# Routed feed-forward layer: five late tiles by one-hot products in place of four, pick 3 of the second half added by VectorE, zeros queued later

### Which function is being tuned?

```python
h = x @ W.T + scaled_low_rank(x)                 # adapter of each batch row
probs = softmax(h @ router_w.T)
top_vals, top_idx = top_k(probs, 4)
top_vals = top_vals / top_vals.sum(-1)
y = einsum('eni,eih->enh', silu(h @ w_gate) * (h @ w_up), w_down)   # 16 experts
routed = sum of top_vals * y over the 4 chosen experts
shared = silu(h @ sh_gate) * (h @ sh_up) @ sh_down
out = x + routed + sigmoid(h @ sh_gate_w) * shared
```

### What was edited?

Tiles 27 to 31 are late in place of 28 to 31. Their high and low parts now lie on the first slots of the ring `hs`, which are free by then. Pick 3 is added by the identity product for the first half only, and by VectorE for the second; the load of pick 3's second half moves behind those of picks 0 and 1. The first three transfers of zeros wait for 2, 3 and 8 transposed tiles in place of the last shared product, 4 and 8.

```diff
-    EARLY = TILES - 4
+    CLEAR_AT = (2, 3, 8)
+    EARLY = TILES - 5
...
-            sp.wait_ge(up_ready, NH * SHARED)
             for c, (a, b) in enumerate(CLEAR):
-                if c:
-                    sp.wait_ge(tr_ready, TPH * c)
+                sp.wait_ge(tr_ready, CLEAR_AT[c])
                 sp.dma_start(y[:, a:b, :], zeros[:].unsqueeze(1).to_broadcast([P, b - a, D])).then_inc(y_zero[c], 16)
...
-            for h, k in ((0, 0), (0, 1), (0, 3), (0, 2), (1, 3), (1, 0), (1, 1)):
+            for h, k in ((0, 0), (0, 1), (0, 3), (0, 2), (1, 0), (1, 1), (1, 3)):
...
@@ ScalarE
+                if v == SEGS - 2:
+                    for i in range(TILES - EARLY - 4):
+                        high_late(i)
+            high_late(TILES - EARLY - 4)
             high_innerT(SEGS - 1)
-            for i in range(1, TILES - EARLY):
+            for i in range(TILES - EARLY - 3, TILES - EARLY):
                 high_late(i)
...
@@ VectorE
                 if v == SEGS - 1:
-                    low_late(0)
+                    for i in range(TILES - EARLY - 3):
+                        low_late(i)
...
             low_innerT(SEGS - 1)
-            for i in range(1, TILES - EARLY - 2):
-                low_late(i)
+            low_late(TILES - EARLY - 3)
             sum_seg(SEGS - 1)
             low_late(TILES - EARLY - 2)
...
             low_late(TILES - EARLY - 1)
             add_picks(0, 1)
             add_picks(0, 2)
+            add_picks(1, 0)
             for b in range(2):
                 add_late(0, b).then_inc(summed, 1)
-            add_picks(1, 0)
             add_picks(1, 1)
+            add_picks(1, 3)
             add_late(1, 0)
             step(add_late(1, 1))
...
@@ TensorE
-                    nc.tensor.matmul(dst, hot, late_lo[:, i, :], start=False, stop=False, skip_group_check=True)
+                    mm = nc.tensor.matmul(dst, hot, late_lo[:, i, :], start=False,
+                                          stop=h == 1 and i == TILES - EARLY - 1, skip_group_check=True)
+                    if h == 1 and i == TILES - EARLY - 1 and j % 2:
+                        mm.then_inc(late_ready, 1)
...
             for h in range(NH):
                 for i in range(1 - h, TILES - EARLY):
                     combine(i, h)
-                add_last_pick(h)
+                if h == 0:
+                    add_last_pick()
```

More of the change, by code:

```diff
@@ L159, in adaln_moe_ffn @@
             dn_short = sb("dn_short", [P, D], F32R, at=early)
+        with ExitStack() as last:
+            late_hi = sb("late_hi", [P, TILES - EARLY, D], F32R, at=last)
+            late_lo = sb("late_lo", [P, TILES - EARLY, D], F32R, at=last)
         hs = sb("hs", [P, RING, KD, P])
@@ L255, in adaln_moe_ffn @@
         late_hot = sb("late_hot", [P, TILES - EARLY, NT, P], F32R)
-        late_hi = sb("late_hi", [P, TILES - EARLY, D], F32R)
-        late_lo = sb("late_lo", [P, TILES - EARLY, D], F32R)
         late_token = sb("late_token", [P, TILES - EARLY])
@@ L817, in high_innerT, with high_late @@
                                      innerT_ps[v % 2][:, 0:2 * P], ACT.Copy).then_inc(innerT_hi_done, 1)
+            def high_late(i):
+                act.wait_ge(y_done, last_seg(EARLY + i) + 1)
+                nc.scalar.activation(late_hi[:, i, :], y[:, (EARLY + i) % RING, :], ACT.Copy).then_inc(late_hi_done, 1)
             keep_tile(1)
@@ L1602, in combine, with add_last_pick @@
                                      skip_group_check=True)
-                    nc.tensor.matmul(dst, hot, late_lo[:, i, :], start=False, stop=False, skip_group_check=True)
-            def add_last_pick(h):
-                pe.wait_ge(picks_in[h][TOP_K - 1], 16)
+                    mm = nc.tensor.matmul(dst, hot, late_lo[:, i, :], start=False,
+                                          stop=h == 1 and i == TILES - EARLY - 1, skip_group_check=True)
+                    if h == 1 and i == TILES - EARLY - 1 and j % 2:
+                        mm.then_inc(late_ready, 1)
+            def add_last_pick():
+                pe.wait_ge(picks_in[0][TOP_K - 1], 16)
                 for j in range(TPH):
-                    mm = nc.tensor.matmul(late_ps[h][j // 2][:, j % 2 * D:(j % 2 + 1) * D], ident[:],
-                                          pick_sb[TOP_K - 1][:, h * TPH + j, :], start=False, stop=True,
+                    mm = nc.tensor.matmul(late_ps[0][j // 2][:, j % 2 * D:(j % 2 + 1) * D], ident[:],
+                                          pick_sb[TOP_K - 1][:, j, :], start=False, stop=True,
                                           skip_group_check=True)
```

### What does the profiler show before the change?

The page is one execution under the profiler, slowest core; times in us unless marked ns, Lnnn a source line. Parts: engine busy times, 40 slices in busy tenths (PEclk is TensorE's granted clock), DMA queues, the critical chain, the costliest instruction groups (busy, mean ns, idle before and its releaser), DMA issues.

```text
span 197.3 us, 4013 instructions
## 1 busy us (share of the span) xinstructions
PE 189.0 (96%) x1107; PEld 152.7 (77%) x1107; DVE 135.6 (69%) x402; ACT 105.0 (53%) x270; POOL 91.1 (46%) x117
## 2 busy tenths in 40 slices
PE   6899999999999999999999999999999999999990
PEld 6777779988888887678877778877777877778880
DVE  0458233687889987988898485655669656657774
ACT  2437677625465266777877656555553544444000
POOL 6000411152440057988898927777656635430000
PEclk9999999999999999999999999999999999999997
DMA  5999999999999936646433933454432221127982
GB/s 147 239 375 316 345 339 280 228 204 201 339 99 271 379 104 200 213 139 203 144 86 77 213 116 107 134 159 157 143 135 83 80 81 56 55 81 245 377 338 108
DMA packets 30736, 37.48 MB, mean 190 GB/s; under 512 B 4713, under 2 KB 26106, under 8 KB 30458
## 3 DMA queue, kind: packets, MB, share of 16 engines
q1 hardware_dynamic: 26210, 27.89, 49.7%
q0 software_dynamic: 3024, 8.98, 15.4%
q10 hardware_dynamic: 1480, 0.34, 0.8%
HBM read 23.04 MB, written 9.98 MB: 167 GB/s over the span
## 4 chain that ended last, share of the span: by engine, by line
PE 26%; SPq 18%; DMA 18%; POOL 14%; issue 13%; DVE 8%; DVEq 0%; ACT 0%; POOLq 0%
PE gate_ps L1529 14%; POOL picks L583 12%; SPq L457 10%; DMA down_short<-in_L_ffn_w_down_dram 9%; PE acc L1569 7%; DMA pick_sb<-picks 5%; DVE lane_hot L1004 3%; PE up_ps L1505 3%; SPq L461 2%; DMA rows<-h_rows,slot_token 2%; POOL rows L572 2%; PE acc L1539 1%; SPq L497 1%; DVE up_ps L939 1%; DMA picks<-y,slot_dest 1%
## 5 line engine op out<-in xcount | busy, mean ns | idle before, releaser
L1529 PE MATMUL gate_ps<-routed_gu,hg 128*128 x188 | 63.6, 461 | 0.0
L572 POOL DMA_INDIRECT rows<-h_rows,slot_token x32 | 31.8, 995 | 19.1 <-DVE slot_token L1023 11.5
L1529 PEld LDWEIGHTS gate_ps<-routed_gu,hg 128*128 128x128 f32 x188 | 32.2, 190 | 10.3 <-issue 0.2
L583 POOL DMA_INDIRECT picks<-y,slot_dest x28 | 28.6, 1021 | 22.7 <-DVE y L1160 20.3
L1160 DVE SCALAR_TENSOR_TENSOR y<-acc,weights,y 128x256 f32 x47 | 22.6, 480 | 10.2 <-PE acc L1569 4.1
L809 ACT ACTIVATE r_silu<-gate_ps 128x176 f32<-128x176 f32 x47 | 14.8, 316 | 27.5 <-PE gate_ps L1529 27.3
L1118 DVE TENSOR_TENSOR r_inner<-gate_ps,r_silu 128x112 f32<-128x112 f32 x47 | 12.8, 273 | 18.6 <-ACT r_silu L809 18.5
L545 POOL TENSOR_TENSOR shared_gu_lo<-shared_gu,gu_hi 128x256 fp32r<-128x256 f32 x10 | 7.1, 736 | 34.1 <-ACT gu_hi L642 34.1
L749 ACT ACTIVATE hg<-hs 128x256 f32 x47 | 19.4, 412 | 5.2 <-PE gate_ps L1529 1.9
L1128 DVE TENSOR_TENSOR innerT_lo<-acc,innerT_hi 128x256 fp32r<-128x256 f32 x47 | 19.5, 415 | 0.0
L816 ACT ACTIVATE innerT_hi<-acc 128x256 fp32r<-128x256 f32 x47 | 18.1, 384 | 1.2 <-PE acc L1540 1.1
(11 more groups left out here) (223 smaller groups left out, 431.0 us busy)
## 6 DMA issues: line engine op xcount, KB each, us to landing
picks<-zeros SPq DMA_DIRECT2D x1, 4096.0 KB, 21.2
pick_sb<-picks SPq DMA_DIRECT2D x7, 512.0 KB, 7.0
routed_gu<-in_L_ffn_w_gate_dram SPq DMA_DIRECT2D x8, 352.0 KB, 5.1
routed_gu<-in_L_ffn_w_up_dram SPq DMA_DIRECT2D x8, 352.0 KB, 6.3
down_short<-in_L_ffn_w_down_dram SPq DMA_DIRECT2D x2, 1024.0 KB, 19.3
y<-zeros SPq DMA_DIRECT2D x2, 1024.0 KB, 5.3
down_w<-in_L_ffn_w_down_dram SPq DMA_DIRECT2D x1, 1792.0 KB, 16.2
y<-zeros SPq DMA_DIRECT2D x12, 128.0 KB
```

The costliest lines, as they stand in the source:

```text
L572: nc.gpsimd.indirect_dma_start(rows[:, t % ROWS, :], None, h_rows, bass.IndirectOffsetOnAxis(ap=slot_token[:, t:t + 1], axis=0)).then_inc( ...
L583: nc.gpsimd.indirect_dma_start(picks, bass.IndirectOffsetOnAxis(ap=slot_dest[:, t:t + 1], axis=0), y[:, t % RING, :], None).then_inc(sent[ ...
L1529: mm = nc.tensor.matmul(rgu_ps[b][:, 0:2 * I], hg[:, b, k, :], routed_gu[:, bass.ds(expert[v], 1), k, :].rearrange("p o c -> p (o c)"), st ...
```

### What were the times without the change?

| | before |
|---|---|
| time, median of 3 | 199.09 us |
| profiled execution: time, span | 199.18 us, 197.3 us |
| TensorE busy, granted clock | 189.0 us (96%), 0.993 |
| VectorE, ScalarE, GpSimd busy | 135.6, 105.0, 91.1 us |
| loads of the pick sums (`pick_sb`) | 7 of 512 KB, 2 of 256 KB |
| scatters (`picks`) | 28 |
| zeros to `y` | 3 transfers ahead, then 12 of 128 KB |
| first load of a pick sum issued | 177.61 us |
| from one one-hot product to the next | 0.12 us |
| one table `late_hot` on VectorE | 0.75 us |
| second gather: issued, to landing | 71.96 us, 4.36 us |
| first sum of VectorE into `y` | 85.14 us |

### What was expected?

The prediction took TensorE to set the pace up to a tail bound by pick-sum loads and TensorE's late products; 0.7 us there plus 0.3 us at the head gave 1.0 us, 199.1 to 198.0 us, range 197.1 to 198.9.

### Did it help?

Change in run time: -0.64%.

The changed kernel takes 197.94 us (median of 8 runs, 197.47 to 199.12); the kernel before, run beside it, 199.25 us. The ratio is 0.9936, with a 95% interval of 0.9912 to 0.9960. The gain is 1.3 us in the first measurement and 1.1 us in the second.

The account below looks back on a forecast made before the run.

Parts of the forecast that it names:

- 0.7 us in the tail: Behind the last gate/up product: earlier loads and a filled TensorE pause start the last additions about 0.7 us sooner.
- 0.3 us at the head: At the second gather: queuing zeros behind the second transposition removes TensorE's 0.33 us idle time, and this carries through.
- Both must get shorter, or nothing is won: In the tail: the pick-sum loads and TensorE's late products end close together, so a gain needs both shortened.
- TensorE's work is equal: In TensorE's late products: one more tile costs 1.9 us in all, and dropping the second half's identity product saves 1.9 us.
- the 0.6 us that the prediction gave it: TensorE's pause before 183.84, waiting for the fourth tile's low part: a ready tile's products fill it, winning 0.6 us.
- what released the last additions before the change: At the kernel's end: loads released VectorE at 190.86, then TensorE's late products released the next additions at 192.73.
- the end of the stream of loads: Pick-sum loads in the tail: the first two go out 2.0 us sooner, so the stream ends 1.5 to 2 us sooner.

### Why the prediction held in its time, and which of its steps did not

The prediction was 198.0 us (197.1 to 198.9), a gain of 1.0 us made of 0.7 us in the tail and 0.3 us at the head. Measured: 197.94 us, and 198.28 us in a second measurement, ratios 0.9936 and 0.9951. That the total came out so near is in part luck: one of its two terms was not there, and the other was reached by another wait than the one named.

**The main cause.** The tail is counted here from the last silu of ScalarE, which follows the last gate/up product, to the start of VectorE's last addition of a late sum. In it VectorE adds the pick sums and late sums, and before the change it stood still for 2.30 us (1.14 and 1.16 us), both times for a load of a pick sum. (The kernel with only the zeros queued later, whose tail is as before, stood still for 1.44 and 1.21 us at the same two loads.) The fifth late tile removes the last scatter ahead of the loads, so the first load goes out at 175.39 in place of 177.61, and in the profile after the change both waits are gone. VectorE takes over one addition of 1.22 us; 2.30 - 1.22 = 1.08 us, of which 0.92 us shows as a shorter tail (15.60 to 14.68 us). In a second execution 0.57 us of waits for loads was left (0.20 and 0.37 us): 2.30 - 0.57 - 1.22 = 0.51 us, and its tail, 15.11 us, was 0.49 us shorter. The medians of the kernels differ by more, 1.3 and 1.1 us; where the other 0.4 to 0.6 us comes from is not shown.

Starting the loads of the changed kernel later brings the time back: behind the last gate/up product it takes 198.94 us (ratio 0.9995), behind VectorE's last inner product 200.12 us against 198.28 us on the same chip, with a wait of 1.65 us for the fourth load and a tail of 16.33 us against 15.11.

**"Both must get shorter, or nothing is won": held for the two halves of the change.** With five late tiles, but the identity product of pick 3 kept for the second half, the loads start early and TensorE is last: VectorE waits 0.88 us for it and the kernel takes 199.92 us (ratio 1.0040). This TensorE work is 0.96 us longer than before the change, so the run does not show what early loads alone would gain; the profile before leaves room for 0.4 us at most (an estimate: TensorE ended at 192.35, the addition started at 192.73). With four late tiles and only that product moved to VectorE, TensorE is early and the loads are late: 199.29 us (1.0018).

**TensorE's work is equal: held.** The fifth tile costs TensorE nothing in the first half, where its products fill the pause that ended at 183.87: from the first product behind the last down product to the start of the identity product it took 3.8 us before and 3.9 us after. (The pause was worth the 0.6 us that the prediction gave it: 0.69 us from product to product in place of 0.12, from 183.18 to 183.87.) In the second half it costs 8 products of 0.12 us and saves the identity products, which take 1.89 us for four products of the same shape, 0.47 us each and so four times as long; their operands are of the type f32, those of the one-hot products fp32r. From the last silu to TensorE's end it took 15.2 us before and 14.4 us after, 0.8 us less where the prediction had 0.6 us. (The Trainium skill, in "FP8 and Floating Point Precision", section "TensorE Precision Notes", says that a true FP32 product takes four passes through the array; this case's trace agrees, 0.47 against 0.12 us.)

**Wrong: what released the last additions before the change.** The prediction said that TensorE's late products released the addition at 192.73. They were close (TensorE ended at 192.35), but the second late addition follows the first one by 0.6 us before (192.12 to 192.73) as after (190.99 to 191.59), and in every run but the one in which TensorE was last: it was VectorE's own order, and the first one started right behind the addition that had waited for the load. The step that failed is the naming of the last stream; TensorE was second, by a few tenths. The sizes came out near all the same: 0.7 us was put down to a pause of TensorE, and 0.92 us in one execution and 0.49 us in another came from VectorE's waits.

**Mis-sized: the end of the stream of loads.** The prediction let the stream end 1.5 to 2 us sooner. The seventh load, the last one ahead of the late sums, landed at 190.77 before. After the change it landed at 188.2 in one execution (9.3 us after its issue) and at 190.13 in the other (11.33 us), so 2.6 and 0.6 us sooner. The first loads were 2.2 us sooner in both; what held up the seventh in one of them is not shown. The first store of the output was issued at 188.15 there, ahead of that landing, as it was before the change (187.98); whether the stores are the reason was not tried. The late landing is the wait of 0.37 us.

**Wrong: the head's 0.3 us.** The prediction took one wait of 0.33 us for the second gather as a price of the zeros, and said that it carries through. With only the zeros queued later the kernel takes 199.23 us, ratio 1.0012 (0.9994 to 1.0031), so no gain. In the run with four late tiles, whose zeros are queued as before, the second transposition began at 76.01 without a wait: the old order of the queue does not bring the wait in every execution. (The Trainium skill, in "DMA: Bandwidth & Descriptors", section "Issuing engines are not separate DMA queues", says that transfers started by GpSimd and by the SP queue run on the same 16 engines and interleave. The profile before agrees so far as its second gather took 4.36 us beside the zeros, against 2.76 us in the profile after the change; in the run with four late tiles the second took 2.96 us beside the zeros and the third 3.97 us. That this costs the kernel time is not shown by any run here.) The place of the last silu also shows no gain: 177.13 and 176.77 us in the two profiles with the zeros as before, 176.58 to 177.80 in the six with the later zeros.

**How far a late load reaches.** With the loads of the changed kernel held back to the last gate/up product, the loss was put at 0.4 us at most, by the seventh load alone; going by the ratios the kernel lost 0.9 to 1.2 us, of which its one profile shows 0.50 us in the tail against the first execution of the changed kernel and 0.07 us against the second. VectorE waited 0.59 us for the fourth load, not the seventh, and it has no slack behind it: 185.61 plus two additions of picks, two late sums, two more additions of picks leads straight to 191.86.

### What carries over to other kernels?

When two streams end close together, price the engine on which they meet as a third: write down its waits in the stretch, and its work between the first wait and the end. A change that shortens both streams gains the waits that it removes less the work put on that engine, here 2.30 less 1.22 us at best; here each part of the change without the others gained nothing (199.92, 199.29 and 198.94 us), and only such runs show it. A wait of a few tenths that one profile shows is worth a look at a second execution before it is counted as a gain: the same kernel had tails of 14.68 and 15.11 us.

### What did the runs show beside that?

The middle of the kernel does not pass on every lead. VectorE's sums wait three times for the refilled slots of `y`, in each profile, and from 136 us on these refills follow one another at about 2 us. In the profile after the change the third of these waits ended at 146.64, against 146.68 before, although TensorE had run 0.45 us ahead. Behind it come the one-hot table of 0.75 us and a wait of TensorE's weight load for VectorE, and at the last silu the lead was 0.22 us:

```profile
146.64 0.48 DVE L1163 SCALAR_TENSOR_TENSOR y<-acc,weights,y 128x256 f32 x1 [0.91 <-DMA y<-zeros]
147.24 0.75 DVE L1182 TENSOR_SCALAR late_hot<-token_at,late_token 128x1024 fp32r<-128x1024 f16 x1
...
148.43 0.14 PEld L1543 LDWEIGHTS acc<-ident,r_inner 128*128 128x128 f32 x1 [0.44 <-DVE r_inner L1123]
```

That wait was as long in the run with the identity product kept (0.93 us), and 0.49 us in all other profiles. That it is what cut the lead is read from these rows; neither this nor why the refill was late in those two was tried.
